# A graph-attention edge loop: message weights copied to PSUM, and slot numbers staged one batch earlier

### What is the reference?

```python
def _L0_gnn_ref(x, W, a_l, a_r, row, col):      # 6250 nodes, 206250 edges, 4 heads of 64
    h = (x @ W).reshape(n, NHEAD, OUT_FEATS)
    h_l = (a_l * h).sum(-1)
    h_r = (a_r * h).sum(-1)
    e = h_l[row] + h_r[col]
    e = jnp.where(e > 0, e, ALPHA * e)
    m = jax.ops.segment_max(e, row, num_segments=n)
    ex = jnp.exp(e - m[row])
    denom = jax.ops.segment_sum(ex, row, num_segments=n)
    att = ex / (denom[row] + 1e-16)
    msg = att[:, :, None] * h[col]
    out = jax.ops.segment_sum(msg, row, num_segments=n)
...
x = x + gnn(xn) + linear_attention(xn)
x = x + experts(layernorm(x))                   # top 2 of 8 experts
```

### What was edited?

A small copy on VectorE puts the exponentials of the tiles that VectorE multiplies (4 groups x 2 tiles x 4 heads, 32 values a partition) into free columns 320 to 327 of the four banks of `ps_sum`. The message product reads its weights there, and no longer in the gathered rows in SBUF. The copy waits for the exponential, and in the first group it stands ahead of the partial sum of the batch before. In SyncE's queue the slot numbers of the next batch are staged ahead of this batch's breaks and ranks, each behind the gathers that read the same ring buffer before.

```diff
+            weights = ps_sum[:, :, 320:320 + VT * HEADS].rearrange("p g (k h) -> p g k h", k=VT)
...
+            def following(i, u):
+                return (i, u + 1) if u + 1 < RING else (i + 1, 0)
+
...
             @block.sync
             def _(sp):
+                def stage(i, u):
+                    wait(sp, f"gathered{u}", i * 16 * BT)
+                    sp.sem_inc(waits_passed, 1)
+                    sp.dma_start(indices[:, u, :], columns[:, bass.ds(i * RING + u, 1), :].rearrange("p a k -> p (a k)")).then_inc(S[f"indices_staged{u}"], 16)
+
+                stage(0, 0)
+
                 def step(i, u):
                     n = i * RING + u
-                    wait(sp, f"gathered{u}", i * 16 * BT)
-                    sp.sem_inc(waits_passed, 1)
-                    sp.dma_start(indices[:, u, :], columns[:, bass.ds(n, 1), :].rearrange("p a k -> p (a k)")).then_inc(S[f"indices_staged{u}"], 16)
+                    if exists(n + 1):
+                        stage(*following(i, u))
                     wait(sp, "in_group_made", n - RING + 1)
...
                     if g == 0:
                         wait(dve, "exp_made", n + 1)
+                        dve.tensor_copy(weights, heads[:, :, :, HD].rearrange("p (g k) h -> p g k h", g=GP)[:, :, 0:VT, :]).then_inc(S["weights_kept"], 1)
+                        if exists(n - 1):
+                            add_sums(n - 1, g)
+                        wait(dve, "weights_kept", n + 1)
                     t = g * GT
                     dve.tensor_tensor(heads[:, t:t + VT, :, 0:HD], heads[:, t:t + VT, :, 0:HD],
-                                      heads[:, t:t + VT, :, HD:HP].broadcast_to([P, VT, HEADS, HD]), ALU.mult).then_inc(S["messages_made"], 1)
+                                      weights[:, g].unsqueeze(3).broadcast_to([P, VT, HEADS, HD]), ALU.mult).then_inc(S["messages_made"], 1)
...
                     for g in range(GP):
-                        if exists(n - 1):
+                        if g and exists(n - 1):
                             add_sums(n - 1, g)
                         messages(n, u, g)
```

More of the change, by code:

```diff
@@ L1005, in attention @@
                      ["ranks_in", "in_row_t_made", "left_copied", "hr_copied", "hr_turned", "so_far_made", "in_group_made", "left_spread", "top_turned", "slot_chain2",
-                      "below_made", "extras_made", "exp_made", "acc_cleared", "in_row_turned", "in_row_kept", "messages_made", "last_messages_made", "summed", "row_chain", "delta_made",
+                      "below_made", "extras_made", "exp_made", "weights_kept", "acc_cleared", "in_row_turned", "in_row_kept", "messages_made", "last_messages_made", "summed", "row_chain", "delta_made",
                       "scale_made", "carried", "part_made", "acc_added", "ready"])
```

### Where does the old version spend its time?

One profiled execution on the slowest core, in us unless ns is written; L12 is line 12 of the kernel. 1 busy time (PEld: TensorE's weight loads), 2 busy tenths in 40 slices (PEclk: granted clock), 3 DMA queues, 4 the chain that ended last, 5 costly groups with the idle time before them and its releaser, 6 DMA issues. The chain is left out here.

```text
span 4349.3 us, 68500 instructions
## 1 busy us (share of the span) xinstructions
PE 2554.7 (59%) x15059; PEld 2018.6 (46%) x15059; DVE 3092.3 (71%) x8003; ACT 1980.1 (46%) x6009; POOL 2099.0 (48%) x2038
## 2 busy tenths in 40 slices
PE   0011157453666666666666666666666437999996
PEld 0011124232444444444444444444444337999996
DVE  7998987746666666666666666666666756888885
ACT  3000012252554555445554455554545445777774
POOL 0000000005777777777777777777777271222221
PEclk9975578676777777777777777777777558999998
DMA  2000000004444444444444444444444236777775
GB/s 74 0 0 0 0 29 28 15 0 135 130 131 131 129 129 127 134 128 129 127 127 132 128 129 128 128 132 129 127 129 128 76 139 191 211 209 217 210 210 163
DMA packets 257521, 502.29 MB, mean 115 GB/s; under 512 B 57260, under 2 KB 163574, under 8 KB 256704
## 3 DMA queue, kind: packets, MB, share of 16 engines
q0 software_dynamic: 107616, 268.44, 23.0%
q1 hardware_dynamic: 140896, 222.28, 16.0%
q10 hardware_dynamic: 8960, 11.04, 0.8%
HBM read 452.74 MB, written 54.33 MB: 117 GB/s over the span
## 5 line engine op out<-in xcount | busy, mean ns | idle before, releaser
L1054 POOL DMA_INDIRECT rows<-table,indices x1808 | 1808.4, 1000 | 1557.9 <-DMA indices<-columns 1008.4
L1250 PE MATMUL ps_sum<-rows,keys 128*128 128x265 f32 x3616 | 1122.5, 462 | 248.8 <-ACT rows L1082 243.7
L1250 PEld LDWEIGHTS ps_sum<-rows,keys 128*128 128x128 f32 x3616 | 781.4, 228 | 486.9 <-ACT rows L1082 213.2
L1082 ACT ACTIVATE rows<-rows 128x64 f32<-128x64 f32 x3616 | 908.1, 338 | 0.0
L1117 DVE TENSOR_TENSOR_SCAN ps_hr<-lane_breaks,ps_hr 16x512 f32<-16x512 f32 x113 | 137.5, 1217 | 473.2 <-PE ps_hr L1226 468.2
L1178 DVE SCALAR_TENSOR_TENSOR acc<-acc,scale,part 128x65 f32 x1808 | 399.5, 283 | 66.5 <-DVE part L1171 17.8
L1675 POOL DMA_INDIRECT sums<-acc,token_i x112 | 179.4, 1601 | 552.0 <-DVE acc L1750 525.3
L1238 PE MATMUL ps_turned<-identb,in_row_t 128*128 128x128 bf16 x1808 | 232.3, 269 | 290.1 <-DVE rows L1140 209.2
L1078 ACT ACTIVATE keys<-ps_turned 128x512 f32<-128x512 bf16 x452 | 265.4, 587 | 264.0 <-PE ps_turned L1238 263.3
L1171 DVE TENSOR_TENSOR part<-ps_sum,scale 128x260 f32<-128x260 f32 x452 | 193.8, 429 | 240.0 <-issue 238.7
L1238 PEld LDWEIGHTS ps_turned<-identb,in_row_t 128*128 128x128 bf16 x1808 | 154.7, 118 | 408.4 <-DVE rows L1140 169.5
(11 more groups left out here) (346 smaller groups left out, 3951.9 us busy)
## 6 DMA issues: line engine op xcount, KB each, us to landing
acc<-in_L_ffn_W_dram SPq DMA_DIRECT2D x112, 1024.0 KB, 5.5
ranks<-ranks_kept SPq DMA_DIRECT2D x113, 512.0 KB
rows<-table,indices POOLq DMA_INDIRECT x1808
acc<-in_slots SPq DMA_DIRECT2D x56, 258.0 KB
table<-acc ACTq DMA_DIRECT2D x49, 130.0 KB, 1.9
X<-in_x_dram SPq DMA_DIRECT2D x6, 1024.0 KB
breaks_kept<-breaks SPq DMA_DIRECT2D x4, 1024.0 KB, 7.1
lane_breaks<-breaks_kept SPq DMA_DIRECT2D x113, 32.0 KB
```

The source lines that it names most:

```text
L1054: pool.indirect_dma_start(rows[:, u, t, 0:TW], None, table, bass.IndirectOffsetOnAxis(indices[:, u, t:t + 1], 0)).then_inc(S[f"gathered{u} ...
L1082: act.activation(heads[:, t, h, 0:HD], heads[:, t, h, 0:HD], ACT.Copy, scale=heads[:, t, h, HD:HP]).then_inc(S["last_messages_made"], 1)
L1250: ins = pe.matmul(ps_sum[:, g, 0:TW + HEADS + 1], in_row[:, g * GT + k, :], rows[:, u, g * GT + k, 0:TW + HEADS + 1], start=(k == 0), stop ...
```

### What were the times without the change?

| | |
|---|---|
| profiled execution | 4351.1 us, span 4349.3 us |
| GpSimd busy | 2099.0 us (48%) |
| VectorE busy | 3092.3 us (71%) |
| ScalarE busy | 1980.1 us (46%) |
| TensorE matmul busy | 2554.7 us (59%) |
| gathers (L1054) | 1808, 1000 ns mean |
| message product on VectorE (L1185) | 452, 686 ns mean |
| partial sum on VectorE (L1171) | 452, 429 ns mean |
| message product on ScalarE (L1082) | 3616, 338 ns mean |

### Did it help?

Run time stayed within half a per cent, up by 0.47%.

The kernel takes 4369.43 us after the change, the median of 5 runs (4368.25 to 4369.69), against 4348.54 us before, measured beside it. The ratio is 1.0047, with a 95% interval of 1.0033 to 1.0061: about 21 us slower, where 56 us faster was forecast.

A forecast was written before the change was run, and what follows sets the result against it. GpSimd was taken to bound the edge stage at 20.88 us a batch over 113 batches; a new floor of 20.3 to 20.5 us gains 0.4 to 0.6 us each, 45 to 65 us, giving 4292 us, range 4262 to 4325 us.

The forecast's parts named there:

- GpSimd's gathers were stretched by the product's second SBUF operand: Gathers beside the message product: one PSUM operand ends their stretch, worth at most 0.77 us a batch, 87 us in all.
- the loop of VectorE, ScalarE and TensorE would be the new floor: Edge stage after the change: this loop limits a batch to 20.3 to 20.5 us, resting on 20.27 us scan to scan.
- the forecast 45 to 65 us: Edge stage: total gain expected, from 0.4 to 0.6 us a batch, once the loop is the floor.
- mostly absorbed by its 3.38 us wait before the next scan: VectorE: the copy and the block-number load behind the exponential make it 0.2 to 0.5 us later, mostly hidden by that wait.
- The outcome that the forecast had for the slow side: First product delayed beyond ScalarE's share, GpSimd still stretched: 0.3 us x 113 gives 4381 us; chance 0.07 of slower by over 0.2%.
- staging the slot numbers earlier brings nothing: SyncE's staging ahead of the gathers: no gain, as the idle time before gathers is the constant 0.30 us of issue.

### Why was the prediction wrong?

The kernel became about 21 us slower (4348.5 to 4369.4 us) because the first message product of each batch came too late. The copy of the weights stands behind the wait for the exponential, and the load of the block number, which used to run during that wait, now stands behind the copy: copy 0.22 us, then 0.68 us of load ahead of the partial sum. With that one load put back ahead of the wait, and everything else of the change kept, the kernel took 4309.9 us, 59.5 us less than the changed kernel and 42 us less than the unchanged one measured beside it (4352.3 us). About two fifths of the loss is the first sum's later start; the rest lies in the first two sums themselves, which take longer at a lower granted clock. With the copy placed behind the first product it took 4310.1 us.

Point by point:

- **That GpSimd's gathers were stretched by the product's second SBUF operand was right, its worth somewhat too high.** The mean gather fell from 1000 to 967 ns, and with only that operand put back into the changed kernel it was 1000 ns again. That is 16 x 0.033 = 0.53 us a batch, where the forecast had at most 0.77 us. It laid all the stretching to the product, but most of what is left stands beside VectorE's making of the row masks: 18 of the 22 us by which the gathers of the changed kernel are over 0.953 us from 1100 to 3300 us belong to gathers that overlap it, as one of 1.40 us that starts 0.17 us into the mask. The Trainium skill, GPSIMD Engine Reference, section Key points, says that GpSimd shares its SBUF interfaces with VectorE and contends with instructions that have two SBUF inputs; here the trace agrees for the 512-element product, where the gather starts during it or up to about 0.1 us before it.
- **That the loop of VectorE, ScalarE and TensorE would be the new floor, at 20.3 to 20.5 us a batch, was right for a loop that nothing delays.** Without two of the 16 gathers the unchanged loop ran at 20.51 us, and the kernel took 4309.3 us. That is the upper edge of the forecast: the 20.27 us from scan to scan on which it rested was one pair of scans, and the shortest of 109 batches. The gain was there to be had: with the block-number load put back, 20.88 to 20.49 us a batch, 0.39 x 113 = 44 us, just under the forecast 45 to 65 us.
- **The step that failed: that the later start of VectorE would be "mostly absorbed by its 3.38 us wait before the next scan".** The size of the delay was foreseen (0.2 to 0.5 us; the first product ends 0.47 us later on average), but it was set against the wrong slack. The wait ahead of the scan is slack of the last product of a batch. The first product has its own consumer, TensorE's first sum, and there the slack was what ScalarE's share takes longer (0.55 us by the ends, 2022.03 against 2022.58 us) less the 0.3 us that TensorE starts later after VectorE's end than after ScalarE's. That leaves 0.25 us for a delay of 0.47 us, and the first sum starts 0.20 us later on average. The outcome that the forecast had for the slow side, a first product behind ScalarE's share and 0.3 us a batch, named this way, but it got 7 chances in 100, and it also had the gathers still stretched, which they were not.
- **What no term of the sum had: 0.2 us at the first sum becomes 0.56 us a batch** (21.05 against 20.49 us with the load put back). Of these the first sum's later start is 0.23 us, and 0.33 us lies in the first two sums: they take 3.71 and 2.22 us on average in the changed kernel, 3.59 and 2.01 us with the load put back, for the same matmuls. These are matmuls of the changed kernel in one of its long batches (start us, duration us), and windows over the stretch ahead of the first sum, most of the first sum, and the end of the first with the second (granted clock in the third number from the right, of 2.4 GHz):

```profile
2180.36 3.90 PE L1264 MATMUL ps_sum<-rows,keys 128*128 128x265 f32 x8 [1.46 <-ACT rows L1092]
...
2184.48 3.05 PE L1264 MATMUL ps_sum<-rows,keys 128*128 128x265 f32 x8
```

```profile
2177.38:2180.28 2.90, 0.75 (x6) 0.34 (x4) 1.99 (x7) 2.64 (x10) 2.29 (x3) 0.50 0.44 121
2180.28:2183.58 3.30, 3.22 (x7) 2.52 (x8) 2.35 (x8) 2.25 (x9) 2.38 (x4) 0.50 0.33 90
2183.58:2187.58 4.00, 4.00 (x18) 3.03 (x17) 3.13 (x13) 2.50 (x9) 3.08 (x4) 0.63 0.41 109
```

  And these are those of the kernel with the copy behind the first product:

```profile
2173.24 3.57 PE L1264 MATMUL ps_sum<-rows,keys 128*128 128x265 f32 x8 [1.30 <-ACT rows L1092]
...
2176.86 2.01 PE L1264 MATMUL ps_sum<-rows,keys 128*128 128x265 f32 x8
```

```profile
2173.48:2176.78 3.30, 3.30 (x11) 2.50 (x12) 2.46 (x9) 2.10 (x9) 2.39 (x4) 0.57 0.34 88
2176.78:2180.78 4.00, 3.48 (x22) 2.80 (x20) 3.32 (x12) 3.71 (x14) 3.08 (x4) 1.00 0.43 111
```

  In the changed kernel the first sum runs at 1.2 GHz (0.50), and the window with the second, of 3.05 us, is at a mean of 0.63; in the other the clock is back at 2.4 GHz (1.00) when the second sum begins, and it takes 2.01 us. Eighteen of 109 batches of the changed kernel are over 21.5 us long, in each of them the second sum takes more than 2.5 us, and neither happens in the two kernels whose first product is on time. The Trainium skill, TensorE: Matmul & The Clock Gate, section What's actually happening, puts it that "the default state is throttled, and activity releases the throttle"; the rows agree, as the clock is at 0.50 (2177.38 to 2180.28 us) after TensorE stood idle for 2.77 and 2.17 us and returns during the sums. That the clock carries these 0.33 us is read from the traces and not shown by a run of its own. A run of the changed kernel with extra transposes in TensorE's waits (4367.9 us) did not raise the clock in the first sums (0.50), so it neither confirms nor contradicts this, and why the clock returns later in some batches stays open.
- **That staging the slot numbers earlier brings nothing was right.** Put alone into the unchanged kernel it gave 4351.2 us against 4350.7 us.

The balance: taking the gathers' hold away is worth 20.88 - 20.49 = 0.39 us a batch, the late first product costs 21.05 - 20.49 = 0.56 us, together 0.17 us x 113 = 19 us slower, beside the measured 21 us.

### What carries over to other kernels?

When work is put behind a wait, look at what used to run during that wait: a register load of 0.7 us that was hidden came out in full here behind a copy of 0.2 us. And price a delay at the first consumer of what is delayed, not at the engine's next long idle time; the slack is the distance to the other engine on which that consumer waits, with each engine's own delay in releasing it. Where two limits lie within 2% of each other, a run that takes one of them away, such as fewer gathers, tells what the other gives before a gain is counted on.

### What was not expected of the hardware?

- TensorE starts 0.05 us after the end of ScalarE's share where that is last (2022.58 to 2022.63 us), but about 0.35 us after the end of VectorE's product where the two end together (2644.10 to 2644.45 us).
- A two-operand instruction of VectorE from SBUF does not always stretch a gather beside it. In the kernel before, the accumulations read `acc` and `part`, both in SBUF, 65 elements a partition, four in 0.88 us, and the gather beside them took the undisturbed 0.95 us (so did the 89 gathers from 1100 to 3300 us that overlap accumulations and no product, on average):

```profile
2008.32 0.95 POOL L1054 DMA_INDIRECT rows<-table,indices  x1 [0.30 <-issue]
2008.37 0.88 DVE L1178 SCALAR_TENSOR_TENSOR acc<-acc,scale,part 128x65 f32 x4
```

- Nor does the product stretch every gather that it overlaps. In the kernel before, 375 gathers (beside no row mask) had been under way for 0.25 us or more when the product began, and they took 0.96 us on average.
- A first product that is 0.5 us late changes the pattern of the whole loop. With it on time, the loop repeats every three batches (20.66, 20.31 and 20.47 us with the copy behind the first product); with it late, about every six, from 20.50 to 21.98 us. The kernel before, with its gather waits, spends 4.05 us from the first sum to the third copy, and 3.85 us with two gathers fewer.
